# An eight-core fusion transformer: transfers ahead of the branch, the branch's sides, the stack loads and one weight's absolute values

## What was changed

Four things: (1) ahead of the branch only the two token weights, the table and the one-hot matrix are loaded; the first two tiles of x, the text and the identity are loaded behind it; (2) the condition is turned, so that the 640-token program stands first and the 512-token program behind `Else`; (3) each side of a stack is loaded by four transfers in place of three, each a plain run of rows (in the side of q, blocks q0 q1 q0 q0 q1 q2; in the side of k, k0 k1 k1 k2 k0 k0), and the second load no longer waits for the first, nor the stores behind it for the second; (4) ScalarE takes the second weight's absolute values behind the third `exp`, and the events that use them come later.

```diff
         def first_loads(sp, act):
             sp.dma_start(wd, t["wd"].rearrange("d e -> (d e)").unsqueeze(0)).then_inc(wd_in, 16)
             sp.dma_start(ws, t["ws"]).then_inc(mix_in, 16)
-            for i in range(2):
-                sp.dma_start(xt[:, i, :, :], t["x"][i]).then_inc(x_in[i], 16)
             act.dma_start(tab, t["table"]).then_inc(consts_in, 16)
             act.dma_start(onehot, t["onehot"]).then_inc(consts_in, 16)
-            act.dma_start(h[:, NT - 1, :], t["txt"]).then_inc(txt_in, 16)
-            act.dma_start(ident[:, :], t["ident"]).then_inc(ident_in, 16)
         first_loads(nc.sync, nc.scalar)
         role = nc.values_load(t["role"], min_val=0, max_val=1)
         def mix_sync(sp):
-            for i in range(2, img_tiles):
+            for i in range(img_tiles):
                 sp.dma_start(xt[:, i, :, :], t["x"][i]).then_inc(x_in[i], 16)
         def mix_act(act):
+            act.dma_start(h[:, NT - 1, :], t["txt"]).then_inc(txt_in, 16)
+            act.dma_start(ident[:, :], t["ident"]).then_inc(ident_in, 16)
...
-        with nc.If(role == 0):
+        with nc.If(role == 1):
+            layers(list(range(NT)), [NT - 1])
+        with nc.Else():
             layers(list(range(NT - 1)), list(range(NT - 1)))
-        with nc.Else():
-            layers(list(range(NT)), [NT - 1])
...
-    FIRST_EXTRA = 2
-    at = [n for n, e in enumerate(events) if e[0] == "exp"][FIRST_EXTRA]
-    events = events[:at] + [x for n, e in enumerate(events[at:]) for x in (extras[n:n + 1] + [e])]
+    ABS_AT, EXTRA_AT = 2, [1, 3, *range(12, 12 + len(extras) - 2)]
+    at = [n for n, e in enumerate(events) if e[0] == "exp"]
+    for x, n in reversed(list(zip(extras, EXTRA_AT))):
+        events.insert(at[n], x)
...
-    loads = 2 * 3 + 2
+    STACK_RUNS = (((0, 0, 2), (2, 0, 1), (3, 0, 1), (4, 1, 2)), ((0, 0, 2), (2, 1, 2), (4, 0, 1), (5, 0, 1)))
+    loads = len(STACK_RUNS[0]) + len(STACK_RUNS[1]) + 2
...
                 for side in range(2):
-                    for blk, prt, n in ((0, 0, 3), (3, 1 - side, 2), (5, 2 - 2 * side, 1)):
+                    for blk, prt, n in STACK_RUNS[side]:
                         first = ((side * KC + g * HG * DH // P) * 3 + prt) * P + g * HG % (P // DH)
-                        src = bass.AP(qk_dram.tensor, first * L,
-                                      [[side * P * L, n], [P // DH * L, DH], [1, HG * L]])
+                        src = bass.AP(qk_dram.tensor, first * L, [[P // DH * L, n * DH], [1, HG * L]])
                         sp.dma_start(stack[blk * DH:(blk + n) * DH, s, side, :, :]
                                      .rearrange("p h t -> p (h t)"), src)\
                           .then_inc(stack_in[s], 16)
...
             load(0)
-            sp.wait_ge(stack_in[0], 16 * loads)
             load(1)
-            sp.wait_ge(stack_in[1], 16 * loads)
             store(2)
             store(3)
             sp.dma_start(prep["wpj2"][:, :, :], t["wpj2"]).then_inc(pj_in, 16)
...
-            pool.wait_ge(extra_out, first_sum + 3)
-            for means in (prep["scale"], prep["scale2"]):
-                step(pool.tensor_scalar(means, means, 1e-5, None, ALU.max))
+            pool.wait_ge(extra_out, first_sum + 2)
+            step(pool.tensor_scalar(prep["scale"], prep["scale"], 1e-5, None, ALU.max))
...
+            pool.wait_ge(extra_out, first_sum + 3)
+            step(pool.tensor_scalar(prep["scale2"], prep["scale2"], 1e-5, None, ALU.max))
             step(pool.tensor_scalar(prep["half2"], prep["scale2"], 0.5, None, ALU.mult))
...
             near_part(2)
-            act.wait_ge(pj_in, 16)
-            take_abs(range(KC, 2 * KC))
             for done in parts_out:
                 act.wait_ge(done, 16)
...
                     act.activation(probs[n % NP][:, 0:tokens], slot(e)[:, 0:tokens], ACT.Exp).then_inc(exp_done, 1)
+                    if n == ABS_AT:
+                        act.wait_ge(pj_in, 16)
+                        take_abs(range(KC, 2 * KC))
```

## What the kernel has to compute

```python
h = einsum('bhid,oi,od->bho', x, L0_tok_weighted_sum, L0_tok_weight)   # x (4, 512, 256, 4)
h = concatenate([h, txt], axis=1)                                      # (4, 640, 256)
h = h + attention(layernorm(h), w_qkv, w_proj, b_proj, rel_bias_table) # 16 heads of 16, bias by distance
h = h + spiking_ffn(layernorm(h), W_fc, W_proj)
h = h + state_space(layernorm(h), ...)                                 # scan over tokens, 16 states
h = h + bitlinear_ffn(layernorm(h), w_fc, w_proj, u, v, fast_b, gate)
# bitlinear: scale = max(mean(|w|, axis=1), 1e-5); w -> clip(round(w / scale), -1, 1) * scale
```

## The kernel as it stood

| | us |
|---|---|
| median of 3 runs | 408.05 |
| lowest, highest | 406.38, 409.94 |
| the profiled execution, its own time | 407.06 |
| its span, slowest core (core 3) | 405.0 |
| spans of cores 0, 2, 4, 6 (role 0, 512 tokens) | 400.0, 400.8, 397.0, 387.9 |
| spans of cores 1, 3, 5, 7 (role 1, 640 tokens) | 404.0, 405.0, 403.8, 402.4 |
| granted TensorE clock, core 2 and core 3 | 0.849, 0.810 |
| busy on core 3: PE, DVE, ACT, POOL | 278.6, 248.0, 168.4, 191.1 |

### Profiler output for the unedited kernel

One profiled execution on the slowest core, in us unless ns is written; L12 is line 12 of the kernel. 1 busy time (PEld: TensorE's weight loads), 2 busy tenths in 40 slices (PEclk: granted clock), 3 DMA queues, 4 the chain that ended last, 5 costly groups with the idle time before them and its releaser, 6 DMA issues. The chain is left out here.

```text
span 405.0 us, 4496 instructions; the slowest of 8 cores (387.9 to 405.0 us)
## 1 busy us (share of the span) xinstructions
PE 278.6 (69%) x1489; PEld 154.2 (38%) x1489; DVE 248.0 (61%) x570; ACT 168.4 (42%) x333; POOL 191.1 (47%) x147
## 2 busy tenths in 40 slices
PE   0898854947995887898699689996196253018637
PEld 0387731113321332333243356885143020017526
DVE  0384324954359679679645270199918599999640
ACT  0123444006523733654487233132144958478011
POOL 0591008004799999999500305050002459769202
PEclk9999965555759899999899899999569755555859
DMA  7698442291000044600300000000000000000000
GB/s 170 203 225 223 120 106 61 80 236 49 0 0 2 0 94 76 236 13 2 106 3 2 1 1 2 0 2 1 0 26 0 0 0 0 1 2 0 0 0 13
DMA packets 13620, 20.81 MB, mean 51 GB/s; under 512 B 5789, under 2 KB 10573, under 8 KB 13078
## 3 DMA queue, kind: packets, MB, share of 16 engines
q1 hardware_dynamic: 12614, 19.13, 18.6%
q10 hardware_dynamic: 976, 1.33, 1.1%
HBM read 18.01 MB, written 2.50 MB: 51 GB/s over the span
## 5 line engine op out<-in xcount | busy, mean ns | idle before, releaser
L1296 DVE CUSTOM_DVE_ANT_0 psum<-psum,bias_q 128x640 f32<-128x640 f32 x80 | 64.9, 840 | 45.1 <-PE psum L230 45.0
L230 PE MATMUL psum<-arena 114*128 114x512 bf16 (+1 forms) x160 | 44.0, 373 | 18.6 <-ACT arena L1391 7.5
L1402 ACT ACTIVATE arena<-psum 128x640 f32<-128x640 f32 x60 | 41.0, 704 | 36.8 <-DVE psum L1313 33.8
L1240 PE MATMUL psum<-arena 114*128 114x128 bf16 (+3 forms) x152 | 35.6, 307 | 10.7 <-ACT arena L1402 7.8
L1515 POOL TENSOR_TENSOR bias_k<-bias_q,arena 128x512 f32<-128x512 f32 x26 | 32.8, 1278 | 19.9 <-ACT bias_q L1701 15.6
L1313 DVE TENSOR_TENSOR psum<-psum,bias_q 128x384 f32<-128x384 f32 (+1 forms) x60 | 31.3, 527 | 16.6 <-PE psum L1240 16.4
L1581 PE MATMUL psum<-arena,picks 96*128 96x128 bf16 (+1 forms) x59 | 15.9, 387 | 36.3 <-ACT bias_q L1701 18.6
L1822 DVE TENSOR_TENSOR_SCAN late<-psum,bias_k 128x512 f32<-128x512 f32 x32 | 37.3, 1205 | 5.5 <-ACT psum L1695 3.8
L1695 ACT ACTIVATE psum<-arena,a_rep 128x512 f32<-128x512 f32 (+1 forms) x64 | 32.1, 531 | 16.8 <-DVE late L1822 13.2
L212 POOL TENSOR_TENSOR arena<-arena 128x384 f32<-128x384 f32 (+2 forms) x24 | 15.9, 664 | 35.4 <-ACT arena L205 34.9
L230 PEld LDWEIGHTS psum<-arena 114*128 114x128 bf16 x160 | 10.7, 106 | 56.0 <-DVE small L1296 20.3
(11 more groups left out here) (188 smaller groups left out, 611.8 us busy)
## 6 DMA issues: line engine op xcount, KB each, us to landing
bias_q<-strip_dram SPq DMA_DIRECT2D x4, 768.0 KB, 10.5
arena<-in_x SPq DMA_DIRECT2D x4, 512.0 KB, 6.5
arena<-qk_dram SPq DMA_DIRECT2D x8, 240.0 KB
arena<-qk_dram SPq DMA_DIRECT2D x8, 160.0 KB
wfc<-in_wfc SPq DMA_DIRECT2D x1, 1024.0 KB, 18.0
wpj<-in_wpj SPq DMA_DIRECT2D x1, 1024.0 KB, 10.6
late<-in_wfc SPq DMA_DIRECT2D x1, 1024.0 KB, 5.3
late<-in_wpj SPq DMA_DIRECT2D x1, 1024.0 KB, 7.3
```

Source lines behind the costliest of these rows:

```text
L230: last = pe.matmul(out[:, a:min(a + 512, n)], lhsT, rhs[:, a:min(a + 512, n)], start=start, stop=stop)
L1240: last = pe.matmul(slot(e)[:, c0:c1], lhsT, stack[0:ROWS, s, 0, hh, c0:c1], start=True, stop=True)
L1296: dve.tensor_tensor_reduce(out=slot(e)[:, 0:L], in0=slot(e)[:, 0:L], in1=bias_q[:, w0:w0 + L], scale=1.0, scalar=LOWEST, op0=ALU.add, op1= ...
L1402: act.activation(probs[n % NP][:, 0:tokens], slot(e)[:, 0:tokens], ACT.Exp).then_inc(exp_done, 1)
```

## Timing with the edit

Change in run time: -3.3%.

The kernel after takes 395.25 us (median of 4 runs, 392.16 to 395.88) beside 408.39 us for the kernel before on the same chip (4 runs): a ratio of 0.9666, 95% interval 0.96 to 0.9732, so 13.1 us off. Some executions of a program on all eight cores run slower, with one die at a lower granted clock, and the ratios leave them out. The profiled execution took 392.16 us, its span is 390.0 us on core 3. The other 640-token cores span 387.9, 389.6 and 384.9 us, the 512-token cores 374.6, 374.7, 376.1 and 375.8 us.

What follows compares the result with a forecast made beforehand. The prediction took the kernel as bound by waits for a branch, transfers and one ScalarE instruction. It summed 1.5 + 4 + 6.5 = 12 us, took 11 off 408.05 and forecast 397 us, range 389 to 405.

Steps and rivals of the forecast that it cites:

- a part repeated or stepped by a three-entry outer loop lands on few queues: Stack load, 13.9 us from first issue to first score matmul: eight plain runs should land in some 9 to 11; 4 us taken.
- the stall goes because the absolute values are taken later: TensorE's 7.27 us wait behind ScalarE's absolute values of the second weight goes if taken after the third exponential; 6.5 us.
- the swap is worth 1.5 us to the long program: Head: turning the branch's sides gains the 640-token program about 1.5 us and costs the 512-token one as much.
- later loads of x might add 1 to 2 us: Head: loading x later, behind the branch, might add 1 to 2 us.
- both kinds of core end near 393 us: End of span: long program gains 12 us, short one about 8 from 4 us less, so both end near 393.
- later work may absorb a little of the gain: Behind the gains: with the clock, a reason to take 11 us off where the long program's sum was 12.
- The granted clock: TensorE's clock, 0.5 in the stretches of the change, may not follow; no size of its own.
- the forecast total of 11 us: Whole kernel: 11 us off the measured 408.05, so 397 us, from a sum of 12 for the long program.

## Afterwards

### Why the prediction held, and where its steps did not

The forecast was 397 us, 389 to 405, faster; 395.25 us was measured. The main cause of the 13.1 us is the form of the stack loads: with the plain runs alone put into the kernel before it took 396.35 us, 10.7 us off, and with the old loops alone put back into the kernel after the ratio rose from 0.9666 to 0.9874 (401.9 us). The rest of the change without the plain runs is thus worth 5.1 us, and 10.7 and 5.1 are more than 13.1, because both cure one stall. The remainder beside the plain runs fits the earlier head, for which the traces show the cause and the times alone don't.

- **Forecast: a part repeated or stepped by a three-entry outer loop lands on few queues. Found: right, and mis-sized.** The forecast took 4 us for it. From first issue to first score matmul core 3 went from 13.9 to 7.0 us, so 6.9. The old load ended with a busy share of two to three of the 16 DMA engines, at 54 to 64 GB/s; in the kernel after the share is 0.96 to 0.97, the second load's part included. The Trainium skill, page "DMA: Bandwidth & Descriptors", section "Why a DMA increments its semaphore by 16 and not by 1", has the rule: the number of engines is the largest, up to 16, that divides the slowest dimension of each side that isn't 1, so an outer loop of three or two gets at most three or two, and a run of 16 or 32 rows gets 16. By that rule, the trace agrees, as far as a mean share can tell: 0.13 to 0.18 of 16 engines is 2.1 to 2.9.
- **Forecast: the stall goes because the absolute values are taken later. Found: it went, 8.2 us for 6.5, but the late values were not needed for it.** The forecast took 6.5 us; ScalarE's first copy of maxima came 8.2 us closer to the scores. But the kernel with the values taken early again took 391.09 us, and with the two waits between the loads back as well 391.11 us: neither is needed once each load takes 7 us. The stall came of the two slow loads, one awaited after the other, ahead of the weight on one queue. With the plain runs alone the weight went out at 67.89 us in place of 80.44, and the wait that was 7.27 us became 0.85. The forecast's way cures it too: with the old loops back, the waits out and the values late, ScalarE's first copy of maxima came 19.2 us behind the first score matmul, where it was 27.2 before and 18.9 after. So there were two cures for one stall, and beside the plain runs the forecast's own was not needed.
- **Forecast: the swap is worth 1.5 us to the long program. Found: no more is shown, and the head gained more than the forecast had.** With the 512-token program first again the kernel took 395.64 us, a ratio of 0.9744 against 0.9666 with overlapping intervals. The side behind Else starts its first matmul near 7.5 us in place of 3.3, but the first side ends later: from its last store's issue core 3 needs 5.6 us when first, 2.2 when second, and in that time it fetches five packets of code (0.05 MB). That cost at the end was not in the sum. The second side's fetches come at its start: in the kernel after core 2 fetches six packets in its first 9 us, core 3 none. The Trainium skill, page "Runtime: NRT & Kernel Launch", section "Instruction fetch mechanics", says that a taken branch to a target outside the engine's current window of two pages waits for the fetch of that page. By that rule, the trace agrees in where the fetches stand.
- **Forecast: later loads of x might add 1 to 2 us. Found: the wrong sign in the traces.** With x, text and identity ahead of the branch again the kernel took 398.88 us, slower by 3.6 us, though not clear of the intervals. TensorE did not start later for it (3.4 us); SyncE did (its next loads at 7.69 us, not 4.03), and its first transfer behind the wait for the far rows went out at 42.45 us, not 36.43, which held up the store of queries and keys to 45.1 us, not 40.67. The 6.2 us that core 3 had won by its first stack load need the small transfers and the swap together: it was issued at 52.08 us before, 51.38 with the swap but the large transfers ahead of the branch, 50.30 with the small transfers but no swap, 45.88 with both.
- **Forecast: both kinds of core end near 393 us. Found: not so.** In the profiled executions the 512-token cores went from at most 400.8 to at most 376.1 us, far from setting the end. Core 2 gained 26.1 us: 1.0 by the first stack load, 6.8 in the load, about 10 up to the first copy of maxima, the rest behind, 3.4 of it at the end.
- **Forecast: later work may absorb a little of the gain. Found: the terms were too small, and so was this.** On core 3 the gain was 21.3 us at the first copy of maxima (6.2 by the first stack load, 6.9 in the load, 8.2 behind it, for 1.5, 4 and 6.5 in the sum) and 15.0 at the end, where the forecast took off 1 for a loss of 6.3. The granted clock hardly followed, as the forecast feared: 0.50 from 66 to 93 us before, 0.61 from 53 to 72 us after. 3.4 went at the end by the branch; about 2 us more in the stage between attention and the scan, 83 to 85 us at a granted clock of 0.88 and 0.84, on core 3 alone (on core 5 82 and 83 us at 0.88 both); the rest in the exponentials. So the forecast total of 11 us stands beside 13.1 measured in good part by luck: too small a gain met too small a loss.

What stays open: the events that use the absolute values were also spread out in the order. Between the first exponential and the second split core 3 went from 27.1 to 17.4 us, yet the whole stretch of exponentials from 126.4 to 127.6. The four splits together take 10.0 us before and 12.7 after, which is 2.6 of what was lost again; for the rest no run isolates a cause. Nor does one say why the late place of the values goes with a third split on GpSimd's work (4.8 to 5.3 us on the 640-token cores of all four kernels that have it, 1.1 to 2.6 us in the two that took the values early). The split accounts for about 3.5 of the 4.8 us between core 5's stretches with late and early values (127.6 and 122.8 us); on core 1 the early values won only 0.8 us.

### What to carry to other kernels

Look at the share of DMA engines during a load that something waits for: a tail at 0.1 to 0.2 of them was here an access whose outermost loop is short, and rewriting it as runs of 16 rows or more was worth more than its own time (10.7 us for a load 7 us shorter), because other transfers waited behind it on the queue. With other transfers in flight the share hides it: the same old loops ran at 0.70 to 1.19 in the kernel without the waits and were as slow. Before moving work to escape a stall, ask what made its input late; with the cause gone the move won nothing here and, if anything, cost some 2 to 4 us. And count both ends of a two-sided branch: here the second side paid at its start, the first at its end.

### What the runs showed of the hardware

- Four VectorE steps on 128x20 values, 0.18 to 0.20 us each when alone, took up to 2.3 us each beside GpSimd's additions of 128x1024 from SBUF: 0.86 us for the first split of maxima, 4.8 to 5.3 us for the third on all four 640-token cores of the kernel after. The Trainium skill, page "SBUF — State Buffer", section "Who interferes with whom", tells of one port pair that casts in a two-port mode or steps with two SBUF inputs share with GpSimd, held for a whole instruction; by that rule, the trace agrees, since 2.22 and 2.27 us are close to the 2.34 us of one such addition.
- A side of this branch, a whole program, costs about 4 us of start when it stands second (7.4 to 7.6 us against 2.8 to 3.4 us at the first matmul, all eight cores of the kernel after) and about 3 us at the end when it stands first (core 3: 5.6 us from the issue of its last store, against 2.2 and 2.5 us in two kernels where its side stands second), with no instruction of the kernel in it.
- With 1.2 MB more ahead of the branch (two tiles of x of 512 KB, the text of 128 KB and the identity of 64 KB), the second side's first matmul starts at 11.1 to 11.9 us in place of 7.4 to 7.6, the first side's at 2.9 to 3.4, in place of 2.8 to 3.4.
